# Second ramp of a two-layer decoder: first maxima on another queue, scores in later slots, the last combine in pieces

**Trace summary.** One profiled execution on the slowest core, in us unless ns is written; L12 is line 12 of the kernel. 1 busy time (PEld: TensorE's weight loads), 2 busy tenths in 40 slices (PEclk: granted clock), 3 DMA queues, 4 the chain that ended last, 5 costly groups with the idle time before them and its releaser, 6 DMA issues.

```text
span 761.2 us, 16260 instructions
## 1 busy us (share of the span) xinstructions
PE 606.3 (80%) x5967; PEld 453.5 (60%) x5968; DVE 499.0 (66%) x1742; ACT 329.2 (43%) x698; POOL 202.9 (27%) x249
## 2 busy tenths in 40 slices
PE   3789999999999976669986035989999995257992
PEld 1667766666656554559986024767766653236992
DVE  3656899998998558764411237667999943666544
ACT  2145656666776632214433012546666661003430
POOL 5111110122221233076631755021111010035411
PEclk9998999999999977769999557989999996557996
DMA  4444554423331400018883144323333120001310
GB/s 115 112 112 101 150 117 110 104 58 84 95 94 35 127 2 28 1 38 226 251 197 113 45 118 108 90 62 90 94 84 75 27 86 28 0 12 49 106 33 28
DMA packets 66609, 64.76 MB, mean 85 GB/s; under 512 B 7977, under 2 KB 60898, under 8 KB 63650
## 3 DMA queue, kind: packets, MB, share of 16 engines
q1 hardware_dynamic: 63602, 57.68, 28.8%
q0 software_dynamic: 2928, 6.04, 3.9%
HBM read 51.14 MB, written 12.06 MB: 83 GB/s over the span
## 4 chain that ended last, share of the span: by engine, by line
PE 46%; DVE 22%; issue 11%; DMA 9%; POOL 5%; ACT 3%; SPq 2%; POOLq 0%; DVEq 0%; ACTq 0%
PE ps L688 6%; PE ps L709 5%; PE ps L666 5%; PE ps L899 4%; DVE ps L1351 4%; DMA stackK<-k_parts_dram 3%; PE ps L913 3%; PE ps L1011 2%; PE ps L691 2%; PE ps L721 2%; PE ps L985 2%; DMA wd_b<-in_L_ffn_wd 2%; PE ps L670 2%; DVE mx L1355 2%; POOL rstd L1974 2%
## 5 line engine op out<-in xcount | busy, mean ns | idle before, releaser
L1123 ACT ACTIVATE arena<-ps 128x512 f32<-128x512 f32 (+1 forms) x320 | 173.2, 554 | 85.1 <-PE ps L691 29.9
L688 PE MATMUL ps<-stackQ,stackK 76*128 76x256 bf16 (+1 forms) x640 | 143.9, 270 | 11.1 <-DMA stackQ<-mT 11.1
L666 PE MATMUL ps<-stackK,stackQ 73*128 73x256 bf16 (+1 forms) x640 | 129.7, 275 | 15.8 <-DMA stackK<-k_parts_dram 14.3
L1355 DVE TENSOR_REDUCE mx<-ps 128x2 f32<-128x256 f32 (+1 forms) x192 | 110.5, 596 | 43.2 <-PE ps L670 24.1
L1351 DVE CUSTOM_DVE_ANT_0 ps<-ps,given 128x256 f32<-128x256 f32 x256 | 100.9, 451 | 3.8 <-PE ps L666 3.6
L688 PEld LDWEIGHTS ps<-stackQ,stackK 76*128 76x128 bf16 x640 | 60.5, 99 | 64.9 <-issue 28.3
L709 PE MATMUL ps<-arena,v_aug 128*32 128x256 f32 (+1 forms) x1280 | 95.8, 373 | 1.9 <-ACT arena L1123 1.1
L1974 POOL TENSOR_TENSOR rstd<-var_eps,neg_half 128x2 f32<-128x2 f32 x36 | 25.4, 707 | 211.6 <-DVE var_eps L1412 211.5
L666 PEld LDWEIGHTS ps<-stackK,stackQ 73*128 73x128 bf16 x640 | 64.4, 103 | 24.9 <-DMA stackK<-k_parts_dram 15.1
L691 PE MATMUL ps<-givenT,ident_b 128*128 128x256 bf16 x256 | 63.3, 273 | 0.0
L1985 POOL DMA_INDIRECT slot_rows<-x_dram,tok x40 | 44.2, 1106 | 44.2 <-DVE tok L1623 34.1
(11 more groups left out here) (291 smaller groups left out, 1194.9 us busy)
## 6 DMA issues: line engine op xcount, KB each, us to landing
stackQ<-q_parts_dram SPq DMA_DIRECT2D x60, 192.0 KB
stackK<-k_parts_dram SPq DMA_DIRECT2D x20, 576.0 KB
wg_b<-in_L_ffn_wg SPq DMA_DIRECT2D x16, 256.0 KB, 3.7
wu_b<-in_L_ffn_wu SPq DMA_DIRECT2D x16, 256.0 KB, 4.1
wd_b<-in_L_ffn_wd SPq DMA_DIRECT2D x16, 256.0 KB, 4.6
q_parts_dram<-q_parts SPq DMA_DIRECT2D x60, 64.0 KB
k_parts_dram<-k_parts SPq DMA_DIRECT2D x20, 192.0 KB
slot_y_dram<-y_rows SPq DMA_DIRECT2D x32, 80.0 KB, 2.6
```

Of the source, the lines that this page charges most:

```text
L666: mm = pe.matmul(dst, stackQ[0:KEY_ROWS, buf, h, qb * P:(qb + 1) * P], stackK[0:KEY_ROWS, buf, h, 0:kw], start=True, stop=kind in (KEYS, G ...
L688: mm = pe.matmul(dst, stackK[:, buf, h, kb * P:(kb + 1) * P], stackQ[:, buf, h, q0:S], start=True, stop=kind == KEYS)
L1123: act.activation(probsT[:, unit % 3, i:i + 2, q0:S], psE[:, at % 3, :].rearrange("p (h q) -> p h q", h=2)[:, :, q0:S], ACT.Exp, scale=SCAL ...
L1355: mm = dve.tensor_reduce(mx[:, qb, h:h + 2], psM[:, at % 3, :].rearrange("p (h k) -> p h k", h=2)[:, :, 0:kw], AX, ALU.max, negate=True)
```

**Starting point.**

| what | value |
|---|---|
| time, median of 3 runs (lowest to highest) | 760.17 us (758.02 to 760.89) |
| the profiled execution's own time | 762.94 us |
| its span in the profile | 761.2 us |
| PE, DVE, ACT, POOL busy | 80%, 66%, 43%, 27% |

**Task.**

```python
x = _layernorm(x + _L0_attn_ref(x, ...), axis=-1)      # layer 0, causal
x = _layernorm(x + _L0_xattn_ref(x, ctx_1024, ...))    # layers 1 and 2, then a feed-forward
x = _layernorm(x + _L0_ffn_ref(x, ...), axis=-1)       # first mixture: top 4 of 32 experts
x = _layernorm(x + _L1_attn_ref(x, ...), axis=-1)      # layer 3, causal window of 128
x = _layernorm(x + _L1_xattn_ref(x, ctx_1024, ...))    # layer 4, given mask
x = _layernorm(x + _L1_ffn_ref(x, ...), axis=-1)       # second mixture: 8 experts

def _L0_ffn_ref(x, ...):
    ...
    contrib = (gathered * (flat_g * keep)[:, None])        # the rows of a token's 4 experts, by gate
    routed = jnp.zeros_like(xf).at[tok].add(contrib)
    return (shared + routed).reshape(b, s, d)

def _L1_attn_ref(x, w_in, b_in, w_out, b_out):
    ...
    scores = jnp.einsum('bhqd,bhkd->bhqk', q, k) / jnp.sqrt(jnp.asarray(HD, x.dtype))
    allowed = (j <= i) & (j >= i - W)
    scores = jnp.where(allowed[None, None], scores, -1000000000.0)
    attn = jax.nn.softmax(scores, axis=-1)
    out = jnp.einsum('bhqk,bhkd->bhqd', attn, v)
    ...
```

**Patch.** Three things differ, all of them in step 12, the first step of the second segment. The DMA of the first half of step 12's maxima is issued on ScalarE's queue right behind the copy that makes them, and no longer on SyncE's. The scores of step 13 (and their row maxima) take slots 6 to 14 of step 12, two to a slot at first, and no longer slots 0 to 14. The combine of the last batch element, which VectorE did behind step 12's last slot, is cut into four pieces in slots 7, 9, 11 and 13: one tile, the other tile, the moments, the normalization.

```diff
--- before.py
+++ after.py
@@ -345,6 +345,7 @@
 
 
         SCORES_IN_SLOT = [2, 1, 1, 1, 1, 1, 1, 1, 1, 1, 1, 1, 1, 1, 1, 0]
+        SCORES_LATE = [0, 0, 0, 0, 0, 0, 2, 2, 2, 2, 2, 2, 2, 1, 1, 0]
         TURN_X, PROJ_Q, PROJ_K, PROJ_V, TURN_NORMED, PROJ_OUT = 2, 3, 5, 7, 9, 11
         TURN_MAX = [12, 1]
         LAST_VALUES, COPY_LAST, TURN_LAST = 0, 0, 2
@@ -362,6 +363,10 @@
         def stage_slot(stage, i):
 
             return -1 if i == -1 else stage
+
+        def scores_in_slot(i, j):
+
+            return (SCORES_LATE if i == SEGMENTS[1][0] else SCORES_IN_SLOT)[j] if j >= 0 else 0
 
         def score_of(c):
 
@@ -383,7 +388,7 @@
                         yield ("o", i - 1, 1)
                     if j == TURN_OUT and lo <= i < hi:
                         yield ("o", i, 0)
-                    for _ in range(SCORES_IN_SLOT[j] if lo <= i + 1 < hi else 0):
+                    for _ in range(scores_in_slot(i, j) if lo <= i + 1 < hi else 0):
                         yield ("s", i + 1, chunk)
                         chunk += 1
                 for k in ITEMS_IN_STEP.get(i, ()):
@@ -555,7 +560,7 @@
                         send_max(i, 1)
                     if i + 2 < hi:
                         send_parts(i + 2)
-                    if lo <= i + 1 < hi:
+                    if lo <= i + 1 < hi and i + 1 != SEGMENTS[1][0]:
                         send_max(i + 1, 0)
                     if i == 0:
                         sp.wait_ge(given_made, 1)
@@ -1068,12 +1073,12 @@
                             turn_max(i + 1, 0)
                         if late and j >= 0:
                             exp_chunk(i, j)
-                        if mid and j >= 0 and SCORES_IN_SLOT[j] > 0:
+                        if mid and scores_in_slot(i, j) > 0:
                             score_chunk(i + 1, chunk)
                             chunk += 1
                         if late and j % 2 == 1 and j >= 3:
                             values_unit(i, (j - 3) // 2)
-                        if mid and j >= 0 and SCORES_IN_SLOT[j] > 1:
+                        if mid and scores_in_slot(i, j) > 1:
                             score_chunk(i + 1, chunk)
                             chunk += 1
                     for k in ITEMS_IN_STEP.get(i, ()):
@@ -1283,6 +1288,10 @@
                             copy_outputs(i, 0)
                         if j == max_slot(i, lo) and mid:
                             copy_max(i + 1, 0)
+                            if i + 1 == SEGMENTS[1][0]:
+                                act.wait_ge(mT_ready, 2 * (i + 1) + 1)
+                                act.dma_start(stackQ[MAX_ROW:ALL_ROWS, (i + 1) % 3, 0:HH, :], mT[:, 0, :])\
+                                    .then_inc(m_loaded[0], 16)
                         if late and j >= 0:
                             exp_chunk(i, j)
                 if lo == 0:
@@ -1667,6 +1676,27 @@
                         elif m == 3:
                             take_tokens(g + AHEAD)
 
+            def combine_tile(t):
+
+                b, j = t // QB, t % QB
+                dve.wait_ge(gathered[t], 16 * K0)
+                for k in range(K0):
+                    link(dve.scalar_tensor_tensor(Y[:, t, :], y_chosen[b][:, j * K0 + k, :], gate[:, t, k:k + 1], Y[:, t, :],
+                                                  ALU.mult, ALU.add))
+                link(dve.tensor_tensor(Y[:, t, :], Y[:, t, :], X[:, t, :], ALU.add))
+
+            def combine_in_step(j):
+
+                last = slice(NT - QB, NT)
+                if j == 7:
+                    combine_tile(NT - 2)
+                if j == 9:
+                    combine_tile(NT - 1)
+                if j == 11:
+                    norm_moments(Y[:, last, :], (B - 1) % 2, ("mixed", B - 1))
+                if j == 13:
+                    norm_apply(Y[:, last, :], X[:, last, :], (B - 1) % 2, ("mixed", B - 1)).then_inc(moe0_ready, 1)
+
             def combine(b):
 
                 tiles = range(QB * b, QB * (b + 1))
@@ -1845,6 +1875,8 @@
                             norm_residual(i - 1)
                         if j == TURN_OUT and late:
                             norm_outputs(i, 0)
+                        if late and i == SEGMENTS[1][0]:
+                            combine_in_step(j)
                         ff = ff_batch(i, lo)
                         if ff is not None:
                             if j == FF_OUTER and ff >= 1:
@@ -1853,8 +1885,8 @@
                                 ff_inner(ff)
                             if j == FF_END and ff >= 1:
                                 ff_end(ff - 1)
-                        if mid and j >= 0:
-                            for _ in range(SCORES_IN_SLOT[j]):
+                        if mid:
+                            for _ in range(scores_in_slot(i, j)):
                                 row_max(i + 1, chunk)
                                 chunk += 1
                                 if chunk % 8 == 0:
@@ -1867,7 +1899,7 @@
                         dve.wait_ge(mask_loaded, 32)
                         dve.tensor_scalar(given[:, :, :], given_i[:, :, :], 0.0, MASKED, ALU.is_equal, ALU.mult)\
                             .then_inc(given_made, 1)
-                    if lo > 0 and i in (lo - 2, lo - 1, lo):
+                    if lo > 0 and i in (lo - 2, lo - 1):
                         combine(i - lo + 3)
                 if lo == 0:
                     feed_forward()
```

**After the run.** Change in run time: -0.58%.

The kernel with the change takes 758.03 us (median of 20 runs, 750.11 to 762.79), the kernel before 760.82 us (20 runs taken beside them). The ratio is 0.9942, with a 95% interval of 0.9921 to 0.9963: 4.4 us faster, between 2.8 and 6.0 us. It compares the fast runs alone; the medians over all runs differ by 2.8 us.

What follows compares the result with a forecast made beforehand. The steps behind were taken as bound by TensorE; 1.3 us won by step 13's start and up to 2 us of clock made about 3.2 us, so 757.0 us, range 753.0 to 761.0 us.

Steps and rivals of the forecast that it cites:

- The first wait: TensorE before step 12, until first maxima land at 471.2 us; at most 3.9 us won, at step 14's transpose of x.
- the crowding: Step 12, slots 6 to 15: VectorE's 8.9 us of maxima share with about 5.5 us combine and some 3 us other work.
- 1.3 us at the transpose for step 15: VectorE ends step 12 near 495.5 us; TensorE reaches its 498.3 us place near 497 us, 1.3 us won.
- Two microseconds of clock: Behind the former standstill in step 13: the clock should not sag to 0.87, worth up to 2 us.
- The gain stays in the steps behind: Later steps are bound by TensorE, 15.00 of 15 us busy, so the gain of about 3.2 us stays.
- The strongest way to the other side: Step 12: full score buffers let combine pieces hold up exponentials; step 13 begins 2 us later, 762 us; slower had 0.08.

Runs made afterwards that it cites:

- the pieces alone: Kernel before with only the last combine cut into pieces in slots 7, 9, 11 and 13 of step 12; queue and score slots as before: 758.51 us, ratio 0.9961.
- the queue and the late scores alone: Whole change with the last combine put back whole behind step 12's slots; first maxima on ScalarE's queue, late scores kept: 763.35 us, ratio 1.003.
- the whole change on the old queue: Whole change with the first maxima's DMA back on SyncE's queue behind the loads for step 13: 756.48 us, ratio 0.9935.

**Why the prediction was right, and which of its steps was not.**

The kernel became 0.58% faster (0.37% to 0.79%), 4.4 us, and the main cause is the cutting of the last combine into pieces. With the pieces alone the time fell to a ratio of 0.9961 (0.9926 to 0.9996), TensorE's wait for the combine went from 3.6 us to none, and its work was 6.2 us ahead at the transpose of step 14's first maxima. Everything else of the change without the pieces gave 1.003 (0.9999 to 1.006) and left the work 1.5 us behind.

- *A forecast of 3.2 us, 757.0 us, and more chance for a gain within 0.5% (0.54) than for one above it (0.38).* The time, 758.03 us, lies near it, and the gain of 0.58% lies just above that border, which its interval takes in. The nearness is in part luck: both terms of the sum were too small, and in the profiled execution 1.75 us were lost in steps that the forecast had put at no change.
- *The first wait goes only in part: at most 3.9 us, since the transpose of x for step 14 waits for its combine.* It held. That transpose came 3.6 us earlier, counted from the transpose of step 12's first maxima, and TensorE waited 1.3 us for the combine just ahead of it.
- *Those 3.9 us less the crowding leave 1.3 us at the transpose for step 15.* This is the step that failed, in its size and in the source of the gain. The gain there was 2.8 us, and it isn't what is left of the early start: with the pieces alone, and the start as late as before, it was 3.6 us; with the queue and the late scores alone the transpose came 1.3 us later than before. The crowding by the pieces is there, but smaller. VectorE worked from the first maxima of step 13 to the end of step 12 nearly without a gap (15.21 of 16.10 us from 477.08 to 493.18 us), where the estimate had 18 us (its own terms, 8.9, 5.5 and 3 us, give 17.4); and TensorE's idle time from the first exponentials to that transpose, its waits for the combines left out, rose from 0.7 to 2.0 us. What the estimate left out is the clock at the start of step 12. In that stretch TensorE's own busy time rose from 22.83 to 24.46 us with the whole change, at a granted clock of 0.85 and not 0.88, and it was 24.1 to 24.5 us in the three kernels with late scores against 22.2 to 23.3 us in the three with early ones.
- *Two microseconds of clock.* The right mechanism, a little small: from the transpose for step 15 to that of step 14's first maxima the kernel took 15.34 us at a granted clock of 0.82, and 12.73 us at 1.00 after the change, 2.6 us. With filler transposes ahead of the wait, the combine as late as before, that stretch took 12.95 us at 1.00. In the times of that kernel the 2 us did not show (ratio 1.0001, 0.997 to 1.0032), so that the clock's share is shown by single traces alone.
- *The gain stays in the steps behind.* Mostly. From the transpose of step 14's first maxima to that of step 19's second, the last step, the kernel before took 101.52 us, the pieces alone 101.70 us, the whole change 103.27 us. In the profiled execution of the latter the clock fell once more, to 0.55 in the window from 551 to 554 us, right behind a stretch in which TensorE was busy 1.48 of 2 us. In the other five kernels TensorE was busy even less at the same place (0.76 of 2 us), the clock read 1.00 behind it, and the steps take 101.5 to 101.7 us. So the cause of that dip stays open, and how often it comes, single traces can't tell.
- *The strongest way to the other side, crowded slots that serialize VectorE and TensorE.* It exists, at 1.9 us of waits of TensorE for the row maxima, but the pieces took more away than that: 3.6 us of standstill, and the slow clock behind it.

Whether the early start and the late scores add anything on top of the pieces stays open: the three kernels with the pieces have ratios of 0.9961, 0.9942 and 0.9935, whose intervals overlap, and the order of what they had won by the transpose of step 14's first maxima (6.2, 5.4 and 3.8 us, for the pieces alone, the whole change and the whole change on the old queue) is not that of their times.

**What to carry to other kernels.**

When one engine does a long block of work behind a step while another waits for its result, look first for that engine's idle time inside the step and put the block there in pieces: here VectorE had been busy 11.72 of the 20.86 us of step 12 ahead of the combine, and the 9.1 us between took in 5.7 us of combine, at a price of 1.6 us in which TensorE waited for row maxima. Count a standstill of TensorE with what it costs behind it at the lower clock; here 3.6 us of waiting had 2.6 us of slow work behind them. And look at the clock before work is held back so that early slots run freely: with the scores held back TensorE took 24.1 to 24.5 us for the work that it did in 22.2 to 23.3 us with the scores in the early slots.

**What had not been expected of the hardware.**

A small DMA (12 KB) issued on ScalarE's queue, at 460.88 us and so between the loads of stackQ and stackK that SyncE's queue issued at 460.09 and 461.50 us, was not fast: 5.75 us from issue to the first use (466.63 us), and 8.60 us from issue to landing with the queue and the late scores alone. From SyncE's queue, behind the loads, it had taken 7.28 us before.

TensorE's clock did not fall with the standstill itself. In the kernel before TensorE's last matmul ahead of the wait started at 494.55 us, the wait ended at 498.38 us, and the granted clock read 0.78 from 496 to 498 us, 0.50 (1.2 GHz) from 498 to 502 us, 0.51 from 502 to 504 us and 1.00 (2.4 GHz) from 504 us on, with TensorE busy all the while behind the wait; so nearly all of the price fell on work behind the wait. The Trainium skill's page "TensorE: Matmul & The Clock Gate", section "Part 1: The HAM clock gate (the "warmup" mystery)", says that the default state is throttled and that activity releases the throttle; the 0.82 behind a wait of 3.6 us, and the 1.00 with filler in its place, agree.
